# A state-space block and a table-coded FFN in one kernel: twelve unread products, one pair's statistics and one residual load are placed anew

**Trace summary.** The page is one execution under the profiler, slowest core; times in us unless marked ns, Lnnn a source line. Parts: engine busy times, 40 slices in busy tenths (PEclk is TensorE's granted clock), DMA queues, the critical chain, the costliest instruction groups (busy, mean ns, idle before and its releaser), DMA issues. The chain is left out here.

```text
span 1365.8 us, 18801 instructions
## 1 busy us (share of the span) xinstructions
PE 1308.9 (96%) x6720; PEld 640.2 (47%) x6720; DVE 938.3 (69%) x1889; ACT 554.6 (41%) x1042; POOL 491.3 (36%) x701
## 2 busy tenths in 40 slices
PE   4899989998999999999999999999999999999997
PEld 2444545554444444444444444444444445444443
DVE  7888869996597657865787568766886565644332
ACT  5666767885434234433333233424342222132120
POOL 1322232233334643453543533354435344401102
PEclk9889999999999999999999999999999999999999
DMA  5045336424301422133211330233114102301201
GB/s 173 17 106 140 82 80 138 105 65 111 85 24 45 118 62 55 31 85 89 74 32 44 96 86 24 62 101 89 28 31 109 54 24 62 93 32 39 70 0 54
DMA packets 132812, 96.16 MB, mean 70 GB/s; under 512 B 102000, under 2 KB 102000, under 8 KB 132720
## 3 DMA queue, kind: packets, MB, share of 16 engines
q1 hardware_dynamic: 124752, 78.74, 22.5%
q10 hardware_dynamic: 7968, 16.23, 4.6%
HBM read 54.05 MB, written 16.78 MB: 52 GB/s over the span
## 5 line engine op out<-in xcount | busy, mean ns | idle before, releaser
L1513 PE MATMUL bank<-fxt,ffn_hi 128*128 128x512 f16 (+1 forms) x1408 | 418.9, 379 | 7.8 <-DVE gact L1898 6.3
L1513 PE MATMUL bank<-fxt,ffn_lo 128*128 128x512 f16 (+1 forms) x704 | 266.8, 379 | 0.0
L1513 PEld LDWEIGHTS bank<-fxt,ffn_hi 128*128 128x128 f16 (+1 forms) x1408 | 139.6, 100 | 177.7 <-DVE gact L1898 9.3
L1527 PE MATMUL bank<-ffn_hi,h_hi 128*128 128x512 f16 (+1 forms) x352 | 133.5, 379 | 0.0
L1527 PE MATMUL bank<-ffn_hi,h_lo 128*128 128x512 f16 (+1 forms) x352 | 133.4, 379 | 0.0
L1527 PE MATMUL bank<-ffn_lo,h_hi 128*128 128x512 f16 (+1 forms) x352 | 133.3, 379 | 0.0
L1407 PE MATMUL bank<-mask,diag 128*128 128x416 f16 x640 | 120.4, 343 | 6.4 <-ACT ffn_lo L956 4.5
L656 POOL TENSOR_TENSOR state<-state,ex 64x512 f32<-64x512 f32 x32 | 36.1, 1129 | 233.3 <-PE bank L1470 232.1
L1008 ACT ACTIVATE gact<-bank,c_gate_half 128x512 f32<-128x512 f32 (+1 forms) x88 | 60.0, 682 | 145.8 <-PE bank L1513 144.0
L1898 DVE SCALAR_TENSOR_TENSOR gact<-gact,bank 128x512 f32<-128x512 f32 (+1 forms) x88 | 60.3, 685 | 85.6 <-ACT gact L1008 84.7
L1771 DVE SCALAR_TENSOR_TENSOR xs<-cin,conv_w_sb,xs 128x512 f32<-128x512 f32 x114 | 103.5, 907 | 20.6 <-ACT xs L897 17.6
(11 more groups left out here) (195 smaller groups left out, 2240.2 us busy)
## 6 DMA issues: line engine op xcount, KB each, us to landing
codes_sb<-codes ACTq DMA_DIRECT2D x76, 208.0 KB, 3.4
ures<-u SPq DMA_DIRECT2D x32, 256.0 KB, 3.0
x_scratch<-x SPq DMA_DIRECT2D x32, 256.0 KB, 2.4
ut<-x_scratch SPq DMA_DIRECT2D x16, 512.0 KB, 4.3
xres<-x_scratch SPq DMA_DIRECT2D x32, 256.0 KB, 3.1
out<-dn SPq DMA_DIRECT2D x32, 256.0 KB, 2.0
ut<-u SPq DMA_DIRECT2D x15, 512.0 KB, 4.4
ffn_hi<-w_in_t SPq DMA_DIRECT2D x4, 580.0 KB, 8.6
```

What stands on the lines that cost most here:

```text
L1513: last = nc.tensor.matmul(bank, wt[:, c0:c0 + w], fxt[:, :, half, k, :], start=(k == 0 and n == 0), stop=(k == KC - 1 and n == 2))
L1527: last = nc.tensor.matmul(banks[FFN_BANKS[turn % 3]][:], h[0:w, m, tok], wt[0:w, d0:d0 + D], start=(m == 0 and n == 0), stop=(m == MB - 1 ...
```

**Old kernel.**

| | before |
|---|---|
| median of three runs | 1364.97 us |
| profiled execution, its time | 1367.52 us |
| its span in the trace | 1365.8 us |
| mean granted TensorE clock | 0.987 of full |
| PE busy | 1308.9 us (96%) |
| DVE busy | 938.3 us (69%) |
| ACT busy | 554.6 us (41%) |
| POOL busy | 491.3 us (36%) |

**Task.**

```python
x = x + layernorm(mamba(layernorm(x)))     # in-projection, causal conv of 4 taps, silu, scan over 64 states, 8 heads,
                                           # y = (scan + D * x) * silu(z), out-projection
x = x + layernorm(ffn(layernorm(x)))       # w = lut[idx] (16 values); h = silu(x @ w_gate.T) * (x @ w_up.T); h @ w_down.T
```

**Patch.** In SyncE's queue the transposition of y's last block of tile 0 now stands before that block's residual load. In GpSimd, for the first two tiles, each sum with the residual is followed by a wait for itself. PE gets twelve products of 512 columns after the last z projection of tile 0; they wait until the decay of block 0 has been read from their bank, and their result is overwritten by the scan. On VectorE the statistics of the first pair of tile 1 move from before the silu of conv outputs 1 to 3 to after them.

```diff
@@ SyncE
                 residual(0, 2)
                 store_x1(0, 1)
+
+                transpose_y(0, 3)
                 residual(0, 3)
-
-                transpose_y(0, 3)
                 store_x1(0, 2)
@@ GpSimd, add_residual
                     x1_ready.inc(nc.gpsimd.tensor_tensor(x1[:], x1[:], ures[:], ALU.add))
+                    if t < LAG:
+                        pool.wait_ge(x1_ready.sem, x1_ready.now(t, c + 1))
@@ TensorE
+                def keep_busy(n):
+
+                    pe.wait_ge(decay_ready.sem, decay_ready.now(0, 2))
+                    for _ in range(n):
+                        nc.tensor.matmul(carried_bank[:], ident_h[:], win_hi[:, 0, 0:D], start=True, stop=True)
@@
                 project_z(0, 3)
+                keep_busy(12)
                 prepare_x(0, 0)
 
                 scan(0, 0)
@@ VectorE
                 conv(0, 2)
-                ln_stats("u", 1, 0)
                 conv_silu(0, 1)
                 conv(0, 3)
                 conv_silu(0, 2)
                 conv_silu(0, 3)
+                ln_stats("u", 1, 0)
                 z_gate(0, 1)
                 z_gate(0, 2)
                 weigh(0, 0)
```

**Effect.** Run time stayed within half a per cent, down by 0.41%.

The changed kernel takes 1359.41 us, median of five runs (1358.92 to 1361.15), against 1364.97 us before, where the median of five runs is the same as that of the first three: a ratio of 0.9959 with a 95% interval of 0.9944 to 0.9973, 5.56 us less. The profiled execution of after took 1360.18 us with a span of 1358.4 us; that of before took 1367.52 us, 2.55 us above its kernel's median. So the two traces differ by 7.4 us of span, and about 2 us of it is one execution's luck.

What follows compares the result with a forecast made beforehand. PE was taken to set the pace, busy for 1308.9 of 1365.8 us. The places' 6 + 4.7 us, less about 1 lost, gave 9.5 to 10 us: 1355.3 us predicted, range 1350.5 to 1361.5.

Steps and rivals of the forecast that it cites:

- The first place: PE's wait ahead of the first scan, filled by twelve products, silu sooner; with the clock held, lead 5 to 6.5 us.
- The second place: y's last block of tile 0, transposed sooner: 3.5 us of PE's wait and about 1 to 1.5 us of clock.
- The loss of about 1 us: Taken off the sum of both places' gains: about 1 us lost in waits that do not move.
- The other side: Clock falls all the same, later statistics hold up GpSimd and tile 1's loads: about 1367 us; chance of slower 0.04.
- GpSimd's waits for its own sums: New waits on GpSimd, claimed to cost a tenth of a us each, off the path.

**Why the prediction came out as it did.**

The forecast was 1355.3 us, 9.7 us faster; measured were 1359.41 us, 5.6 us faster. The direction and both places were right, and the size of both was too large. PE, which sets the pace, had lost time before in two places: idle and then at half clock around the first scan, and idle for the transposed y before the fifth.

**The first place, the term that was mis-sized most.** The forecast said that twelve unread products in PE's wait ahead of the first scan, with silu 1.6 us sooner, would hold the clock, and that the lead would be 5 to 6.5 us by the time the first decoding is done. The products took 2.76 us, as forecast, and silu was 1.11 us sooner in the trace of after (58.73 us), 1.6 in one without the products. But the clock fell all the same, near 64.2 us, and the lead at the second scan was 2.75 us, 2.95 in a second execution. The forecast had even named the cause: the decayed matrix, which VectorE makes for the scan's next products, is not ready sooner, 62.88 us against 62.49 before, since the statistics stand ahead of it on VectorE at their new place as at their old one. It had not drawn the conclusion that PE, now sooner at that point, would stand idle for 1.45 us there and lose the clock behind it. The runs bear this out from two sides. With six more unread products in that idle stretch the clock stayed at 1.00 from 60 to 75 us, and first to second scan took 25.82 us instead of 28.8. With the statistics back at their old place PE waited for silu instead, behind the twelve products, and for the matrix no more; the clock held too, and that stretch took 24.22 us, 5.8 us under the 30.02 of before: this is the size the forecast had. These are single traces, but over all runs the mean clock was 0.995 in both kernels against 0.993 in the whole change.

**The second place was read from one long wait.** The forecast took PE's wait of 3.51 us for the transposed y and 1 to 1.5 us of clock behind it as the gain of transposing ahead of the residual load, 4.7 us together. The mechanism was right: the transposition is issued 0.03 us after its data is ready instead of 6.85, and PE no longer waits. Between the two profiled executions the stretch from the fourth to the fifth scan even shrank by 5.67 us: 3.51 of the wait, 1.3 of clock (from the first product with y to the scan 4.03 us and then 2.69) and 0.6 of a wait for ScalarE that was gone too. But with the old order put back in the changed kernel the wait was 1.68 us at the full clock, and the stretch took 32.79 us against 30.81: 2.0 us. The transposition was there 4.94 us after its issue in that trace and 6.77 us in the trace of before, so the wait read before was the longer of the two that were seen. With the new order alone, PE met a wait of 1.7 us for ScalarE's copies of decoded weights instead, that stretch took 32.57 us, and the kernel took 1364.67 us against 1366.34 us.

**The loss of about 1 us** in waits that do not move was right for the trace of after (8.16 us of lead at the fifth scan, 7.4 at the end) and too small for the second execution of the same kernel (7.07 and 4.9). What is lost behind the second scan is not steady either: in the second execution 2.95 us of lead became 1.26 by the third scan, with waits of PE of 3.4 us for VectorE and 1.4 us for tile 1's transposed x, and with the statistics put back 5.29 us became 3.35, with waits of 3.2 us for VectorE and 1.3 us for ScalarE; in the trace of after it was 2.75 and 2.48, with the second idle stretch filled 7.03 and 6.64.

**The other side.** The forecast's strongest way to a slower kernel was that the clock falls all the same and that the later statistics hold up GpSimd and tile 1's loads, at about 1367 us. The first half came. The second did not show: the lead jumped to 8.16 us at the fifth scan, and the second execution lost its 1.7 us between the second and the third scan as the kernel with the statistics at their old place did.

**GpSimd's waits for its own sums** were forecast to cost a tenth of a microsecond each and to be off the path. They were not tried by themselves; one of them follows the sum at 156.10 us in the trace of after, and around it the lead did not shrink (2.48 us at the third scan, 2.49 at the fourth).

**The main cause of the outcome.** It is the first scan's place: PE is idle there for 1.01 and 1.45 us instead of 5.23 and runs less of the first decoding at half clock (from 64.2 to 74.5 us in the trace of after, from 56.7 to 77.2 before). With only the queue's order changed, and GpSimd's waits with it, the kernel took 1.7 us less than before (0.9991, 0.9978 to 1.0004), with the whole change 5.6 us less in both measurements (0.9959 and 0.9960, the wider interval 0.9944 to 0.9976). These intervals just do not overlap, so some 4 us hang on the products and the statistics. By themselves, with the old order and without GpSimd's waits, they gave 2.8 us (0.9983, 0.9966 to 0.9999).

The queue's order gave 1.7 us alone, and the change without it lost 2.8 us. The traces show its ground, PE's wait of 3.51 or 1.68 us for the transposed y that is gone; by time neither difference is clear of noise.

Within the first place, the kernel with the products taken out stood at 0.9976, some 2 us behind the whole change, with overlapping intervals. Its clock says more: over ten runs each the mean was 0.990 without the products and 0.993 with them, 0.989 in the kernel before. Its trace was 0.2 to 0.4 us behind at the second scan and 0.9 to 2.0 us at the fifth. With the statistics put back the kernel was at 0.9957: their move brings nothing that can be measured, and going by the traces it puts PE's idle stretch where the clock falls behind it. How the 4 us divide between the two, and why a better clock (0.995) brought no shorter time, stays open.

**What to carry to other kernels.**

In these traces a wait filled with unread products held the clock only where PE then ran on: look for the next wait behind the one that is filled, which may be for work on another engine that does not move. And a held clock is not yet time: with that next wait filled too the clock was better and the median the same (1361.50 against 1361.17 us). A gain read from one wait for a DMA should be taken from several executions, as the same transposition, from its issue to PE's first product with it, took 4.94 us in one trace and 6.77 in another of a like kernel. And a lead gained early is worth what the next waits leave of it; follow the start of the same instruction through the kernel, not only the busy shares.

**What the runs showed of the hardware.**

The clock did not go by the sum of PE's idle time alone. With two idle stretches of 1.01 and 1.45 us, 5.5 us of work apart, it fell (near 64.2 us, and near 62.9 in a second execution), and with 0.27 and 1.45 us, in the kernel with the queue's old order, it fell too (near 64.7); with 1.02 and 1.46 us, only the 2.76 us of the twelve products apart, it held up to 98 us. The same kernel met the fall at different points, 1.3 us apart, and that alone changed the group behind it from 2.57 to 3.65 us. The Trainium skill, "TensorE: Matmul & The Clock Gate", Part 1, says that the gate goes by how busy PE has been recently and that the point of the transition varies from run to run. These traces agree: it fell at 64.2 and at 62.9 us in two executions of one kernel.

The runs of one kernel spread more than its profile tells: the kernel before took 1361.99 to 1372.71 us over twenty runs on one chip, with mean clocks of 0.987 to 0.993.
